# Two sequencers instead of one issue the loads of pass 1 in a graph-convolution kernel

### What does this kernel compute?

```python
def adjacent_mat(a):                      # a: 1354 x 1354, float32
    a = a + eye(1354)
    deg = sum(a, axis=1)
    dinv = where(deg > 0, deg ** -0.5, 0)
    return dinv[:, None] * a * dinv[None, :]

S = adjacent_mat((adj + adj.T) * 0.5)
y = adj @ S                               # Coefficient2 is adj
y = y @ x                                 # x: 1354 x 512
out = layernorm(x + y, axis=-1)           # mean, variance, eps 1e-5
```

### What was edited?

ScalarE's sequencer issues every load of adjt. Strips 1 and 2 are issued right behind the three pieces of strip 0, and each later one three strips ahead, after ScalarE has made w_hi of strip d. SyncE issues adj and x as before, without adjt between them.

```diff
--- before.py
+++ after.py
@@ -30,6 +30,7 @@
     HW2 = 768
     TW = 1376
     SPLIT = 64
+    AHEAD = 3
     KH = FULL // 2
     DUP1 = 48
     DUP2 = TAIL - DUP1
@@ -204,6 +205,14 @@
             at = ((2 * i + h) % 4) * HW2
             return w[:, at:at + KH * m]
 
+
+        def load_rows(eng, dst, src, k, done):
+            if k < FULL:
+                eng.dma_start(dst[0:P, :], src[k * P:(k + 1) * P, :]).then_inc(done, 16)
+            else:
+                eng.dma_start(dst[0:SPLIT, :], src[k * P:k * P + SPLIT, :]).then_inc(done, 16)
+                eng.dma_start(dst[SPLIT:TAIL, :], src[k * P + SPLIT:N, :]).then_inc(done, 16)
+
         @block.sync
         def _(sp):
             def load_x(d):
@@ -212,15 +221,7 @@
 
                     sp.wait_ge(x_hi_done, d - NX + 1)
                     sp.wait_ge(x_lo_done, d - NX + 1)
-                load_rows(xs[:, e, :], x, k, x_here[e])
-
-            def load_rows(dst, src, k, done):
-
-                if k < FULL:
-                    sp.dma_start(dst[0:P, :], src[k * P:(k + 1) * P, :]).then_inc(done, 16)
-                else:
-                    sp.dma_start(dst[0:SPLIT, :], src[k * P:k * P + SPLIT, :]).then_inc(done, 16)
-                    sp.dma_start(dst[SPLIT:TAIL, :], src[k * P + SPLIT:N, :]).then_inc(done, 16)
+                load_rows(sp, xs[:, e, :], x, k, x_here[e])
 
             for c, (c0, c1) in enumerate(chunks(0)):
                 sp.dma_start(ring_strip(0, P, c0, c1), adj[0:P, c0:c1]).then_inc(ca_here[c], 16)
@@ -235,8 +236,7 @@
                     else:
                         sp.wait_ge(w_hi_done, all_of(hi_pieces, j))
                         sp.wait_ge(w_lo_done, all_of(lo_pieces, j))
-                load_rows(ring_strip(d, P, 0, N), adj, k, a_here[d])
-                load_rows(AT[:, k, :], adjt, k, at_here[d])
+                load_rows(sp, ring_strip(d, P, 0, N), adj, k, a_here[d])
                 load_x(d)
 
             def pack_high(hi, done):
@@ -254,7 +254,7 @@
                 sp.dma_start(words(t_lo[TAIL:TAIL + DUP2, :N]), words(t_hi[DUP1:TAIL, :N])).then_inc(done, 16)
 
             def load_residual(i):
-                load_rows(xs[:, i % NX, :], x, i, res_here[i % NX])
+                load_rows(sp, xs[:, i % NX, :], x, i, res_here[i % NX])
 
             sp.wait_ge(x_hi_done, loaded(T) + 1)
             sp.wait_ge(x_lo_done, loaded(T) + 1)
@@ -351,6 +351,12 @@
             for c, (c0, c1) in enumerate(chunks(0)):
                 act.dma_start(AT[:, 0, c0:c1], adjt[0:P, c0:c1]).then_inc(ct_here[c], 16)
 
+            def load_at(d):
+                load_rows(act, AT[:, LOADS[d], :], adjt, LOADS[d], at_here[d])
+
+            for d in range(1, AHEAD):
+                load_at(d)
+
             def x_high(d):
                 k, e = LOADS[d], d % NX
                 p = rows(k)
@@ -388,6 +394,8 @@
             for d in range(NT):
                 x_high(d)
                 w_high(d)
+                if d + AHEAD < NT:
+                    load_at(d + AHEAD)
             act.wait_ge(dinv_done, NT)
             for k in range(3):
                 w2_high(k)
```

### Where does the old version spend its time?

How to read it: one execution, slowest core, us unless ns; L and a number is a source line. 1 busy time by engine, 2 the same in 40 slices (tenths; PEclk the granted TensorE clock), 3 DMA queues, 4 the chain that set the end, 5 groups by cost and what they waited for, 6 DMA issues and landing times.

```text
span 175.8 us, 2136 instructions
## 1 busy us (share of the span) xinstructions
PE 167.8 (95%) x780; PEld 139.2 (79%) x780; DVE 104.5 (59%) x208; ACT 50.9 (29%) x70; POOL 22.7 (13%) x40
## 2 busy tenths in 40 slices
PE   6979999999999999999999999999999999999970
PEld 6968888888888887777788888888888888888970
DVE  6688997967998538184154637436364363541532
ACT  2144444324443356372171122112211122110000
POOL 1123423412441000000000101011010110100101
PEclk9999999999999999999999999999999999999996
DMA  5999999999943900012011022211312111101011
GB/s 176 405 415 413 410 404 413 401 181 319 406 122 74 297 0 2 0 35 60 0 37 34 0 75 82 85 60 60 119 50 75 60 35 60 60 4 60 2 57 35
DMA packets 8898, 24.53 MB, mean 140 GB/s; under 512 B 1162, under 2 KB 1418, under 8 KB 8888
## 3 DMA queue, kind: packets, MB, share of 16 engines
q1 hardware_dynamic: 8436, 23.68, 39.1%
q10 hardware_dynamic: 452, 0.71, 1.2%
HBM read 20.21 MB, written 2.77 MB: 131 GB/s over the span
## 4 chain that ended last, share of the span: by engine, by line
PE 87%; issue 4%; DMA 3%; DVE 2%; POOL 1%; ACTq 0%; POOLq 0%; ACT 0%; DVEq 0%
PE bank L582 18%; PE bank L580 18%; PE bank L581 18%; PE bank L619 9%; PE bank L624 9%; PE bank L629 9%; DMA AT<-in_adjt 3%; PE bank L587 3%; PE bank L586 3%; ACTq L352 0%; DVE stats L512 0%; DVE xs L509 0%; POOLq L82 0%; POOL power L307 0%; POOL rstd L312 0%
## 5 line engine op out<-in xcount | busy, mean ns | idle before, releaser
L581 PE MATMUL bank<-u_lo,w_hi 128*128 128x512 f32 (+1 forms) x96 | 35.6, 371 | 0.0
L582 PE MATMUL bank<-u_hi,w_lo 128*128 128x512 f32 (+1 forms) x96 | 35.6, 371 | 0.0
L580 PE MATMUL bank<-u_hi,w_hi 128*128 128x512 f32 (+1 forms) x96 | 35.6, 371 | 0.0
L386 ACT ACTIVATE w_hi<-AT 128x640 fp32r<-128x640 f32 (+1 forms) x22 | 15.7, 718 | 51.1 <-PE bank L587 28.3
L509 DVE TENSOR_TENSOR xs<-bank,xs 128x512 f32<-128x512 f32 (+1 forms) x12 | 7.8, 646 | 28.4 <-PE bank L587 28.4
L582 PE MATMUL bank<-v_hi,w_lo 128*128 128x512 f32 (+2 forms) x62 | 23.8, 383 | 0.0
L580 PE MATMUL bank<-v_hi,w_hi 128*128 128x512 f32 (+2 forms) x62 | 23.8, 383 | 0.0
L581 PE MATMUL bank<-v_lo,w_hi 128*128 128x512 f32 (+2 forms) x62 | 23.8, 383 | 0.0
L504 DVE TENSOR_TENSOR w_lo<-AT,w_hi 128x640 fp32r<-128x640 f32 (+1 forms) x22 | 17.4, 793 | 5.3 <-ACT w_hi L386 5.1
L312 POOL TENSOR_TENSOR rstd<-veps,mhalf 128x1 f32<-128x1 f32 (+1 forms) x11 | 6.0, 550 | 111.9 <-DVE veps L524 111.9
L580 PEld LDWEIGHTS bank<-u_hi,w_hi 128*128 128x128 f32 (+1 forms) x96 | 17.3, 181 | 3.2
(11 more groups left out here) (54 smaller groups left out, 179.6 us busy)
## 6 DMA issues: line engine op xcount, KB each, us to landing
AT<-in_adjt SPq DMA_DIRECT2D x9, 677.0 KB, 17.3
xs<-in_x SPq DMA_DIRECT2D x20, 256.0 KB, 5.5
ring_early<-in_adj SPq DMA_DIRECT2D x7, 677.0 KB, 17.1
out<-xs SPq DMA_DIRECT2D x10, 256.0 KB, 2.0
ring_own<-in_adj SPq DMA_DIRECT2D x2, 677.0 KB, 12.0
ring_own<-in_adj SPq DMA_DIRECT2D x2, 256.0 KB, 4.0
AT<-in_adjt ACTq DMA_DIRECT2D x2, 256.0 KB, 4.2
t_hi<-t_hi SPq DMA_DIRECT2D x2, 253.9 KB
```

The lines of the kernel that those rows point to most:

```text
L386: nc.scalar.activation(at_part(w_hi, i, h, m), at_source(i, h, m), ACT.Copy).then_inc(h_hi_done, 1)
L580: nc.tensor.matmul(dst, hi, v_high, start=first, stop=False)
L581: nc.tensor.matmul(dst, hi, v_low, start=False, stop=False)
L582: return nc.tensor.matmul(dst, lo, v_high, start=False, stop=last)
```

### How fast was the old version?

| what | value |
| --- | --- |
| time, median of three runs (lowest, highest) | 177.53 us (177.32 to 177.56) |
| time of the profiled execution | 177.6 us |
| its span | 175.8 us |
| TensorE (PE) busy | 167.8 us, 95% |
| VectorE (DVE), ScalarE (ACT) busy | 104.5 us, 50.9 us |
| granted TensorE clock, mean | 0.992 |
| load rate in the 40ths of the span from the second to the eighth | 401 to 415 GB/s |
| bytes of SyncE's queue, of ScalarE's | 23.68 MB, 0.71 MB |

### What did the forecast say?

The prediction took TensorE as the bound, busy for 167.8 of 175.8 us. Its terms summed to 0 removed and 0 added, perhaps a few tenths at the start, giving 177.6 us, range 177.2 to 178.3.

### What happened to the run time?

New time over old: 1.0107, so slower.

| what | before | after |
| --- | --- | --- |
| time, median of five runs | 177.46 us (177.26 to 177.56) | 179.15 us (178.79 to 179.93) |
| ratio, 95% interval | | 1.0107 (1.0093 to 1.0122) |
| profiled execution, its span | 177.6 us, 175.8 us | 179.93 us, 178.1 us |
| granted TensorE clock, mean | 0.992 | 0.982 |
| ScalarE's queue, SyncE's queue | 0.71 MB, 23.68 MB | 7.35 MB, 17.04 MB |

The change made the kernel 1.7 us slower. Two of the five executions, the profiled one among them, show a mean granted clock of 0.98 and took 179.93 and 179.84 us; the other three, at 0.992 to 1.0, took 178.79 to 179.15 us.

The account below looks back on a forecast made before the run.

Parts of the forecast that it names:

- Strip 1 was to be whole 0.6 us later: Loads of strip 1: if both queues share evenly, whole only after about 0.26 MB more, 0.6 us at 405 GB/s.
- a margin of 0.4 us at w_hi: Strip 1: first w_hi starts at 14.34 us, takes half of 1.34 us, ends 0.4 us before TensorE wants it.
- from strip 2 on the strips were to gain 1.5 us each: Later strips on TensorE: about 1.5 us gained each, being 4.0 us apart on VectorE against 5.5 on TensorE.
- Three strips ahead: Later loads of adjt: three strips ahead are some 12 us, claimed to be more than a load needs.
- x of strip 0 could come 0.94 us later for free: Strip 0: x lands at about 7.64 us, ScalarE then waits 0.94 us for dinv; delay counted as 0.
- the prediction's rival: Strip 0: adjt's rows crowd out x's, x lands 1.7 us later, TensorE starts 0.75 later, 178.3 us; slower 0.27.
- The table load behind two more issues: ScalarE at the start: table load moves back about 1 us, inside a 4.22 us wait; counted as 0.

### Why was the prediction wrong?

Forecast was no change, 177.6 us (177.2 to 178.3); measured were 179.15 us, ratio 1.0107 (1.0093 to 1.0122).

**The main cause.** The second queue changed the order in which loads land, not the rate. Strips of adjt that ScalarE issues ahead land before or beside older loads that still stand on SyncE's queue. x of strip 0 landed 1.7 us later, strip 1 was whole 1.9 us later (12.7 us instead of 10.8) and strip 2 some 1.7 us later (16.5 instead of 14.8). VectorE goes through the strips in order, so it reached the sums of strip 2 at 17.15 us instead of 14.96: 0.8 us because it was done later with strip 0, 0.9 us idle for strip 1 of adj, 0.6 us idle for strip 2 of adj. VectorE makes w_lo of strip 1 (the low part of the scaled strip) only behind those sums, so it is ready at 20.43 us instead of 18.23, and TensorE, which had 0.8 us to spare there, gets its pass over w_lo late. Nothing after it catches up, since TensorE waits nowhere behind it in either profile.

Three runs show it. With SyncE issuing strips 1 to 3 of adjt in the old order and ScalarE strips 4 to 10, the sums of strip 2 started at 15.12 us and the kernel took 177.71 us (ratio 1.0019, 1.0008 to 1.0029): the loss is the order of the first strips, and not the seven strips that ScalarE still issued. With strip 3 too on ScalarE's queue, it landed just ahead of strip 2, so that strip 2 alone was late (sums at 16.97 us); TensorE waited 1.09 us for w_lo of strip 1, and the kernel took 178.92 us. Making w_lo of strip 1 ahead of the sums of strip 2 in that kernel, with the loads as they were, brought it to 177.53 us (ratio 1.0006, 0.9997 to 1.0016).

No run makes w_lo of strip 1 first in the changed kernel itself. There w_hi of strip 1 was late as well: its first piece was done at 16.53 us, and TensorE had wanted it at 15.39. By these two numbers some 1.1 us would have been left, an estimate.

One number collects the loss of all runs but one, the start of TensorE's pass over w_lo of strip 1 (19.02 us before):

| kernel | time, us | pass starts, us | later by | span longer by |
| --- | --- | --- | --- | --- |
| the change | 179.15 | 21.34 | 2.32 | 2.3 |
| the change with 17 instead of 10 warm-up products | 178.85 | 20.17 | 1.15 | 1.3 |
| strips 1, 2 of adjt issued by SyncE | 178.92 | 20.31 | 1.29 | 1.5 |
| x of strip 0 in halves, one on each queue | 179.36 | 20.74 | 1.72 | 1.8 |
| only strip 1 of adjt ahead of x's split | 178.97 | 20.20 | 1.18 | 1.3 |
| strips 1, 2 of adjt in pieces of columns | 180.19 | 21.43 | 2.41 | 2.5 |
| strips 1 to 3 of adjt issued by SyncE | 177.71 | 18.88 | -0.14 | -0.1 |
| strips 1, 2 issued by SyncE, w_lo of strip 1 first | 177.53 | 18.82 | -0.20 | -0.1 |

The table says by when the loss is complete, not that w_lo is all of it. TensorE's idle time for w_lo was 1.09 us in the third row, 0.93, 0.59 and 0.87 us in the three below it; with the strips in pieces 1.13 us at w_hi of strip 1 came first, with x in halves a start 0.5 us late. The exception is a run with strips 1 and 2 issued by SyncE and the others only two ahead by ScalarE (182.38 us): its pass started at 19.06 us, and it lost its time on later strips.

**Step by step.**

- Strip 1 was to be whole 0.6 us later, which VectorE's work on strip 0 and a margin of 0.4 us at w_hi (0.5 by its rows: the first piece is a quarter of the strip and takes 0.51 us, not half of 1.34) were to cover, and from strip 2 on the strips were to gain 1.5 us each: this is the step that failed. Strip 1 was whole 1.9 us later and its sums started 1.7 us later. Its part of adj alone took 9.8 us from its issue instead of 6.4; at 410 GB/s these 3.4 us are 1.4 MB, an estimate, as much as the two strips of adjt on the other queue. The gain from strip 2 on was there (before, the first piece of w_hi of strip 2 was done at about 18.9 us and wanted at 20.83), but margins were read at w_hi only. w_lo of strip 1 stands behind the sums of strip 2 in VectorE's program, it had 0.8 us, and strip 2 had landed within 0.2 us of VectorE's turn (14.8 and 14.96 us).
- Three strips ahead were to be more than a load needs. They were: TensorE waits for no later strip. But the step asked only whether the strips pulled ahead come in time, not whose bytes they displace.
- x of strip 0 could come 0.94 us later for free, and the delay was counted as 0: mis-sized. x came 1.7 us later and TensorE started at 10.55 us instead of 9.87, almost what the prediction's rival said, in which the longer rows of adjt crowd out x (1.7 and 0.75 us). The start alone is 0.68 of the 2.3 us; the same late x also put VectorE 0.8 us back.
- The table load behind two more issues cost nothing, as forecast: it started 1.7 us later, not 1, ended at 5.1 us, and ScalarE then waited 4.23 us for x.
- Not foreseen: the longer idle time of TensorE, 2.42 us against 1.17. In the profiled execution the granted clock then fell to 0.50, the lower level of 1.2 GHz, and that put 0.9 us on top (21.34 against 20.43 us). With seven more warm-up products the clock stayed at 1.00 and the kernel took 178.85 us (178.83 to 179.28), so most of the loss is not the clock.

The Trainium skill, "DMA: Bandwidth & Descriptors", section "Issuing engines are not separate DMA queues", says that DMAs of all issuers run on the same 16 engines and interleave, and that issuing from several engines saves only issue time. The trace agrees on the rate: a mean of 407 GB/s after, 409 before. The Trainium skill, "DMA: Bandwidth & Descriptors", section "Queues, rings and completion order", says that each DMA engine takes turns between the queues that have work for it. No run here shows the turns themselves. What the runs add is what that did to the order: with strips 1 and 2 of adjt on SyncE's queue, strip 3 on ScalarE's, issued 4.45 us after strip 2, landed 0.3 us earlier.

**Open.** Why x of strip 0 lands 1.7 us later is not settled. With the early rows of adjt cut to 2 KB or less it landed about 1.3 us earlier again, which speaks for turns whose length goes by the size of rows or of transfers. With x split over both queues the half on SyncE's landed at 7.7 us and the half on ScalarE's at 9.2, which a simple taking of turns does not give. And with the same loads and only a longer warm-up x landed 0.5 us earlier than in the profile of the change (8.8 against 9.3 us), so differences of that size between single profiles say little.

### What carries over to other kernels?

When loads move to a second queue, expect what was seen here: the rate stays and the order of landing changes. List, strip by strip, which older bytes each early load will pass, and whether the consumer of those has slack. Read slack at every operand of the bottleneck engine, not only at the first one, and follow the program order of the engine that makes it, since work for an earlier strip may stand behind the wait for a later one. A load that runs ahead is not free while the DMA engines are full, as they were here (DMA share 1.01 to 1.04).

### What did the runs show of the hardware?

One load of 0.69 MB, on ScalarE's queue beside a long backlog on SyncE's, took 7.5 us from issue to landing (issued at 14.36 us, in the run with two strips ahead; the next load on its queue was issued 4.6 us later). The total rate in that time was 413 GB/s. So about 3.1 MB moved (7.5 x 0.413), and the load had less than a quarter of the bytes, not half. In three other runs the first such load took 6.8, 7.4 and 7.7 us, and later ones, with one load in front of them, 7.0 to 8.2 us. What they wait for behind the other queue no run separates.
